# Decoder layer on eight cores: banks of the attention loop's side products, v's bias terms in fp32, softmax sums gathered alone

## The diff under test

- Side products no longer share one bank. Those that VectorE reads take their turn with the scores in a ring of four banks; those that ScalarE reads take their turn with the transposed scores in a ring of three. Each waits for the product that last held its bank.
- v's bias terms stay in fp32 (`chunk_in` becomes fp32 too): `dve_split_all` is gone. The v projection stands in steps -6 and -4, two row tiles each.
- The unnormalized context is no longer gathered on TensorE. ScalarE writes the even heads, scaled, straight into `ctx_T`, VectorE adds the odd heads, and TensorE gathers the softmax sums only.
- The maximum over v's weights stands ahead of the first `y` of k; that over o's weights is taken in four pieces in four steps; GpSimd scales v's and o's weights in four pieces.
- Some side products, weight sums and roundings stand in other steps; the sums of three FFN pieces move from ahead of the loop into it.

```diff
...
         chunk_of = keep("chunk_of", [P, S], BF16)
-        split = keep("split", [P, CB + 6])
-        chunk_in = keep("chunk_in", [P, 4, S], BF16)
+        split = keep("split", [P, CB + 2 + 4 * CB])
+        chunk_in = keep("chunk_in", [P, 4, S])
...
@@ -236,11 +237,14 @@
 
 
 
-        def dve_weight_scale(dve, i, w_raw):
+        def dve_weight_max(dve, i, w_raw, ks=slice(0, KD)):
+
+            dve.wait_ge(E(f"raw_in_{WEIGHTS[i]}"), 16)
+            link(dve, dve.tensor_reduce(am[:, ks], w_raw[:, ks], AX.X, ALU.max, apply_absolute_value=True))
+
+        def dve_weight_scale(dve, i):
 
             w = WEIGHTS[i]
-            dve.wait_ge(E(f"raw_in_{w}"), 16)
-            link(dve, dve.tensor_reduce(am[:], w_raw, AX.X, ALU.max, apply_absolute_value=True))
             link(dve, dve.tensor_scalar(s_col[w][:], am[:], 1.0 / QMAX, TINY, ALU.mult, ALU.max))
             dve.reciprocal(rs[:, i, :], s_col[w][:]).then_inc(E("rs_done"), 1)
...
-        def dve_split_all(dve, i):
-
-            whole, rest, high, middle = b_tmp[:, i % 2, 0, :], b_tmp[:, i % 2, 1, :], b_bf[:, i % 2, 0, :], b_bf[:, i % 2, 1, :]
-            dve.wait_ge(E("split0"), i + 1)
-            dve.wait_ge(E("split_in"), 16)
-            link(dve, dve.tensor_scalar(high, whole, split[:, CB:CB + 1], None, ALU.mult))
-            link(dve, dve.tensor_tensor(rest, whole, high, ALU.subtract))
-            link(dve, dve.tensor_scalar(middle, rest, split[:, CB + 1:CB + 2], None, ALU.mult))
-            dve.tensor_tensor(bias_parts[WEIGHTS[i]][:], rest, middle, ALU.subtract).then_inc(E("split_low"), 1)
-
...
-            s_bank, st_bank, pv_bank = psum[0:3], psum[3:6], psum[6]
...
             MISC_AT = {8 * g - 2: ("nm", g) for g in range(NG)}
-            MISC_AT.update({-1: ("q", 1), 0: ("k", 1), 15: ("q", 2), 17: ("k", 2), 29: ("q", 3), 31: ("k", 3)})
+            MISC_AT.update({-1: ("q", 1), 0: ("k", 1), 17: ("q", 2), 19: ("k", 2), 29: ("q", 3), 31: ("k", 3)})
             MISC_AT.update({min(16 * ct + 23, STEPS + LAG + 1): ("ctx", ct) for ct in range(KD)})
-            MISC_AT.update({2: ("attn", 0), 4: ("attn", 1), 7: ("attn", 2), 9: ("attn", 3)})
-            MISC_AT.update({11: ("turned", 0), 13: ("turned", 1), 18: ("turned", 2), 20: ("turned", 3)})
-            MISC_AT.update({26: ("rows", 3), 10: ("total", 0), 33: ("total", 1)})
...
+            MISC_AT.update({2: ("attn", 0), 4: ("attn", 1), 8: ("attn", 2), 10: ("attn", 3)})
+            MISC_AT.update({12: ("turned", 0), 13: ("turned", 1), 16: ("turned", 2), 18: ("turned", 3)})
+            MISC_AT.update({26: ("rows", 3), 15: ("total", 0), 33: ("total", 1)})
+            LEAD = {-AHEAD: ("rows", 2), 2 - AHEAD: ("bias", 2)}
+            READ_BY_ACT = [("attn", i) for i in range(KD)] + [("turned", i) for i in range(KD)] + [("rows", 3)]
+            READ_BY = {"s": lambda i: ("max", i + 1), "t": lambda i: ("exp", i + 1), "bias": lambda i: ("split0", i + 1),
+                       "nm": lambda i: ("nm_added", i + 1), "q": lambda i: ("y", 2 * i + 1), "k": lambda i: ("y", 2 * i + 2),
+                       "ctx": lambda i: ("ctx_rec", i + 1), "total": lambda i: ("ws", i + 1),
                        "turned": lambda i: ("turned", i + 1), "attn": lambda i: ("attn_T", i + 1),
-                       "rows": lambda i: ("row_out", 2)}
...
-
-                at = ORDER.index(n)
-                if at:
-                    what, i = MISC_AT[ORDER[at - 1]]
+                       "rows": lambda i: ("row_out", i - 1)}
+            d_order, a_order = [], []
+            for n in range(-AHEAD, STEPS + LAG + 9):
+                if n % 2 == 0:
+                    d_order += [("s", m) for m in (n + AHEAD, n + AHEAD + 1) if m < STEPS]
+                    a_order += [("t", m) for m in (n, n + 1) if 0 <= m < STEPS]
+                for job in (LEAD.get(n), MISC_AT.get(n)):
+                    if job:
+                        (a_order if job in READ_BY_ACT else d_order).append(job)
+
+            def ring_of(job):
+                return (a_order, A_RING) if job in a_order else (d_order, D_RING)
+
+            def bank_of(*job):
+
+                order, ring = ring_of(job)
+                return ring[order.index(job) % len(ring)]
+
+            def pe_free(pe, *job):
+
+                order, ring = ring_of(job)
+                at = order.index(job)
+                if at >= len(ring):
+                    what, i = order[at - len(ring)]
                     name, count = READ_BY[what](i)
                     pe.wait_ge(E(name), count)
 
 
-            SUM_AT = dict(zip((2, 4, 6, 8, 10, 20, 22, 24, 26, 29, 31), range(5, LOOPED)))
+            SUM_AT = dict(zip((0, 1, 3, 5, 7, 10, 12, 14, 20, 22, 24, 27, 29, 31), range(2, LOOPED)))
             SUM_AT.update(zip((68, 69), range(LOOPED, LOOPED + 2)))
-            ROUND_AT = dict(zip((12, 14, 16, 18, 21, 23, 25, 27, 35, 37, 39, 41, 43, 45, 47, 49), range(LOOPED)))
-
-            W_V_AT, W_O_AT, O_SCALED_AT, X_AGAIN_AT = -5, 33, 29, 36
+            ROUND_AT = dict(zip((16, 18, 20, 22, 24, 26, 28, 30, 36, 38, 40, 42, 44, 46, 48, 50), range(LOOPED)))
+
+            W_V_AT, W_O_AT, O_SCALED_AT, X_AGAIN_AT = -7, 33, 29, 36
...
@@ -431,7 +443,7 @@
                 for k in range(KD):
                     pe.matmul(bank, n_T[:, k, tok], w_int["v"][:, k, :], start=k == 0, stop=False)
                 for j in range(4):
-                    last = pe.matmul(bank[:, block_of(j)], chunk_in[:, j, tok], bias_parts["v"][:], start=False, stop=j == 3)
+                    last = pe.matmul(bank[:, block_of(j)], chunk_in[:, j, tok], b_tmp[:, 0, 0, :], start=False, stop=j == 3)
                 last.then_inc(E("v_mm"), 1)
...
-                if m - 2 > 0:
-                    pe.wait_ge(E("max"), m - 2)
-                pe.matmul(s_bank[m % 3], heads_of["q"][g % 4][row_tile(j), qt * P:(qt + 1) * P], heads_of["k"][g % 4][row_tile(j), :],
+                pe_free(pe, "s", m)
+                pe.matmul(bank_of("s", m), heads_of["q"][g % 4][row_tile(j), qt * P:(qt + 1) * P], heads_of["k"][g % 4][row_tile(j), :],
                           start=True, stop=True).then_inc(E("s_mm"), 1)
...
                     dve.wait_ge(E("nm_mm"), g - 1)
-                dve.tensor_reduce(neg_max[:, g % 2, qt, at:at + 1], s_bank[m % 3], AX.X, ALU.max, negate=True).then_inc(E("max"), 1)
...
                     pe.wait_ge(E("nm_added"), g + 1)
-                if n - 2 > 0 and a == 0:
-                    pe.wait_ge(E("exp"), n - 2)
+                if a == 0:
+                    pe_free(pe, "t", n)
                 kt = 2 * part + a
-                return pe.matmul(st_bank[n % 3][:, a * TQ:(a + 1) * TQ], heads_of["k"][g % 4][row_tile(j), kt * P:(kt + 1) * P],
+                return pe.matmul(bank_of("t", n)[:, a * TQ:(a + 1) * TQ], heads_of["k"][g % 4][row_tile(j), kt * P:(kt + 1) * P],
...
-                act.activation(probs[:, 2 * part:2 * part + 2, j, :], st_bank[n % 3].rearrange("p (a t) -> p a t", t=TQ),
+                act.activation(probs[:, 2 * part:2 * part + 2, j, :], bank_of("t", n).rearrange("p (a t) -> p a t", t=TQ),
                                    ACT.Exp).then_inc(E("exp"), 1)
...
                 for j in range(GH):
-                    at = (HD + 1) * (2 * GH * (g // 2) + 2 * j + g % 2)
+                    at = (HD + 1) * (2 * GH * (g // 2) + 2 * j + g % 2) - HD * (g % 2)
...
@@ -520,35 +531,39 @@
             def act_pv(act, g):
                 act.wait_ge(E("pv_mm"), KT * (g + 1))
                 if g // 2 > 0:
-                    act.wait_ge(E("ctx_mm"), g // 2)
+                    act.wait_ge(E("sums_mm"), g // 2)
+                    act.wait_ge(E("ctx_sum"), g // 2)
+                if g % 2 == 0:
+                    act.wait_ge(E("v_scale"), 2)
+                    act.activation(ctx_T[:, g // 2, :], pv_bank[:, 0:TQ], ACT.Copy, scale=v_scale[:, 0, g // 2:g // 2 + 1]).then_inc(E("ctx_half"), 1)
                 act.copy(pv_sb[:, g % 2, :], pv_bank[:, 0:TQ]).then_inc(E("pv"), 1)
 
-            def sums_bank(ct):
-                return s_bank[0] if ct == KD - 1 else misc
-
-            def pe_ctx(pe, ct, half_of):
+            def dve_v_scale(dve):
+                dve.wait_ge(E("parity_in"), 16)
+                dve.wait_ge(E("rs_done"), 3)
+                for h in range(2):
+                    dve.tensor_scalar(v_scale[:, h, :], s_col["v"][:], parity[:, h:h + 1], None, ALU.mult).then_inc(E("v_scale"), 1)
+
+            def pe_ctx(pe, ct):
 
                 pe.wait_ge(E("pv"), 2 * ct + 2)
-                if half_of == 1 and ct == KD - 1:
-                    pe.wait_ge(E("max"), STEPS)
-                bank = sums_bank(ct) if half_of == 1 else misc
                 for h in range(2):
-                    last = pe.matmul(bank[:, half_of * TQ:(half_of + 1) * TQ], gather[:, 2 * half_of + h, :], pv_sb[:, h, :],
-                                     start=h == 0, stop=h == 1)
-                last.then_inc(E(("ctx_mm", "sums_mm")[half_of]), 1)
```

(132 more changed lines are left out.)

5 lines of the change are left out of this document (1 added, 4 removed).

## The computation

```python
# attention (quantized projections), H = 512, HEADS = 32, HEAD_DIM = 16, CHUNK = 64
WQ, WK, WV, WO = (_quant_weight(w).T for w in (q_weight, k_weight, v_weight, o_weight))
    # s = max|w| over the last axis / 7;  clip(round(w / s), -8, 7) * s
result, ch_bias, n = _chunk_decompose(x.reshape(bsz * tgt, H))
    # per chunk of 64 rows: subtract (max + min) / 2 of each channel, int4 with a scale by group
def proj(w_orig, w_dq_t, b):
    y = result @ w_dq_t + ch_bias @ w_orig.T
    return y.reshape(-1, H)[:n] + b
Q = (proj(q_weight, WQ, q_bias) * 16 ** -0.5).reshape(bsz, tgt, 32, 16)
K, V = proj(k_weight, WK, k_bias), proj(v_weight, WV, v_bias)   # shaped alike
probs = softmax(einsum('bqhd,bkhd->bhqk', Q, K), axis=-1)
ctx = einsum('bhqk,bkhd->bqhd', probs, V).reshape(bsz * tgt, H)
r2, cb2, n2 = _chunk_decompose(ctx)
x = _layernorm(x + r2 @ WO + cb2 @ o_weight.T + o_bias)
# cross term: energy of ctx_1024 with itself, softmax, x mixed by it
attention = softmax(query @ key.T, axis=-1)
x = _layernorm(x + einsum('bln,bmn->blm', x, attention))
# FFN: Hadamard turns, int8 activations, ternary weights (scale = mean|w|)
x = _layernorm(x + h_bitlinear(silu(h_bitlinear(x, w_gate)) * h_bitlinear(x, w_up), w_down))
```

## Where the time went without the edit

| | |
|---|---|
| time, median of 2 runs | 257.3 us (256.54 to 258.05) |
| profiled execution | 258.28 us, span of the slowest core 256.4 us |
| spans of the 8 cores | 251.8 to 256.4 us |
| TensorE matmul busy | 197.7 us (77%) |
| VectorE busy | 172.1 us (67%) |
| ScalarE busy | 122.0 us (48%) |
| GpSimd busy | 88.8 us (35%) |
| granted TensorE clock, mean per core | 0.904 to 0.922 |

### Profiler output for the unedited kernel

How to read it: one execution, slowest core, us unless ns; L and a number is a source line. 1 busy time by engine, 2 the same in 40 slices (tenths; PEclk the granted TensorE clock), 3 DMA queues, 4 the chain that set the end, 5 groups by cost and what they waited for, 6 DMA issues and landing times. The chain is left out here.

```text
span 256.4 us, 3822 instructions; the slowest of 8 cores (251.8 to 256.4 us)
## 1 busy us (share of the span) xinstructions
PE 197.7 (77%) x1422; PEld 117.4 (46%) x1422; DVE 172.1 (67%) x324; ACT 122.0 (48%) x233; POOL 88.8 (35%) x88
## 2 busy tenths in 40 slices
PE   0009658681699989957779879987989899999971
PEld 0007322430145555633435435536545588849640
DVE  1999997749707456765998897356775564418863
ACT  0200644380036994734765335365993698601510
POOL 0297121299101055990729990000001950000000
PEclk9999988655579999977999998999599999999999
DMA  5999999910220005464022665000000003330011
GB/s 147 245 353 301 287 321 325 310 42 0 80 86 1 3 0 166 110 219 166 0 84 77 208 210 164 3 0 0 0 3 0 1 6 110 95 119 3 0 41 42
DMA packets 14056, 27.73 MB, mean 108 GB/s; under 512 B 1747, under 2 KB 5203, under 8 KB 14038
## 3 DMA queue, kind: packets, MB, share of 16 engines
q1 hardware_dynamic: 14038, 27.49, 34.4%
HBM read 24.86 MB, written 0.52 MB: 99 GB/s over the span
## 5 line engine op out<-in xcount | busy, mean ns | idle before, releaser
L471 DVE TENSOR_REDUCE neg_max<-banks 128x1 f32<-128x512 f32 x64 | 42.4, 682 | 21.8 <-PE banks L459 21.7
L459 PE MATMUL banks<-k_heads,q_heads 32*128 32x512 f32 x128 | 46.5, 730 | 10.4 <-DVE neg_max L471 9.7
L504 ACT ACTIVATE probs<-banks 128x512 f32<-128x512 f32 x64 | 36.3, 602 | 34.2 <-PE banks L494 34.2
L494 PE MATMUL banks<-q_heads,k_heads 32*128 32x256 f32 x256 | 39.0, 416 | 0.0
L585 POOL TENSOR_SCALAR f_raw<-f_raw,f_rec 128x1024 f32<-128x1024 f32 x24 | 27.9, 1168 | 11.7 <-DVE f_rec L580 11.7
L562 ACT ACTIVATE f_dump<-f_raw 128x1024 bf16<-128x1024 f32 x24 | 25.4, 1061 | 2.9 <-PEq L722 2.9
L494 PEld LDWEIGHTS banks<-q_heads,k_heads 32*128 32x128 f32 x256 | 23.9, 192 | 3.6 <-issue 1.2
L459 PEld LDWEIGHTS banks<-k_heads,q_heads 32*128 32x128 f32 x128 | 12.9, 206 | 25.5 <-issue 16.7
L516 PE MATMUL banks<-probs,v_st 128*32 128x256 f32 x256 | 20.9, 402 | 1.8 <-ACT pv_sb L524 0.9
L593 POOL TENSOR_SCALAR f_int_all<-f_raw 128x1024 bf16<-128x1024 f32 x16 | 16.9, 1055 | 1.4
L1105 POOL TENSOR_TENSOR rstd<-vare,half 128x1 f32<-128x1 f32 x2 | 1.1, 548 | 43.9 <-DVE vare L1368 43.9
(11 more groups left out here) (230 smaller groups left out, 401.6 us busy)
## 6 DMA issues: line engine op xcount, KB each, us to landing
f_raw<-in_ffn_dram SPq DMA_DIRECT2D x24, 512.0 KB, 5.1
f_raw<-hy SPq DMA_DIRECT2D x16, 128.0 KB
f_int_all<-in_xT_dram SPq DMA_DIRECT2D x4, 256.0 KB, 4.6
f_int_all<-in_q_dram SPq DMA_DIRECT2D x1, 1024.0 KB, 9.0
f_int_all<-in_k_dram SPq DMA_DIRECT2D x1, 1024.0 KB, 11.6
f_int_all<-in_qT_dram SPq DMA_DIRECT2D x1, 1024.0 KB, 13.7
f_int_all<-in_kT_dram SPq DMA_DIRECT2D x1, 1024.0 KB, 14.3
f_raw<-in_v_dram SPq DMA_DIRECT2D x1, 1024.0 KB, 13.9
```

Of the source, the lines that this page charges most:

```text
L459: pe.matmul(s_bank[m % 3], heads_of["q"][g % 4][row_tile(j), qt * P:(qt + 1) * P], heads_of["k"][g % 4][row_tile(j), :], start=True, stop= ...
L471: dve.tensor_reduce(neg_max[:, g % 2, qt, at:at + 1], s_bank[m % 3], AX.X, ALU.max, negate=True).then_inc(E("max"), 1)
L494: return pe.matmul(st_bank[n % 3][:, a * TQ:(a + 1) * TQ], heads_of["k"][g % 4][row_tile(j), kt * P:(kt + 1) * P], heads_of["q"][g % 4][ro ...
L504: act.activation(probs[:, 2 * part:2 * part + 2, j, :], st_bank[n % 3].rearrange("p (a t) -> p a t", t=TQ), ACT.Exp).then_inc(E("exp"), 1)
```

## Measured

Faster: a run takes 4.1% less time than it did.

The changed kernel takes 247.7 us (median of 11 runs, 245.24 to 249.22) against 258.0 us for the kernel before, measured beside it. The ratio is 0.959, with a 95% interval of 0.956 to 0.962: 4.1% faster. The forecast was 245.8 us with a range of 239 to 252.5 us. In some executions the cores of one die are granted a lower clock and the time is longer, and the ratios leave these out.

A forecast was written before the change was run, and what follows sets the result against it. TensorE was taken to bound the loop, but to be held by waits and a falling clock around v's projection and the first gather. Terms summed to about -13 us, taken as -11.5: 245.8 us, range 239 to 252.5 us.

The forecast's parts named there:

- splitting v's bias into three bfloat16 parts: Before the attention loop: without this split, v matmuls fill TensorE's 7.32 us idle gap; net gain 5 us.
- v's row scales: At the v projection: they no longer hold TensorE for 2.33 us; 1.5 us more gained.
- denser work: Around the v projection: fuller TensorE work should lift its clock earlier; no separate size given.
- fp32 bias matmuls: At v's bias terms: they cost about 5 us more at half clock, half of that at full.
- the first gather: In the loop: rings and o's weight maximum in pieces should return about 5 us there.
- the second gather: In the loop: rings and pieces should return 2 us there.
- gathering sums alone: At the context gathers: drops half the gather matmuls, 2.08 of 4.1 us at the first; perhaps 3 us over all.
- three more weight sums on ScalarE: Early in the loop: ScalarE, busy 9.50 of 10 us, receives them; scores wait for exponentials, charged 3 to 4 us.
- taken off 1.5 us: Whole kernel: the sum of about -13 us was taken as -11.5 because waits tend to reappear elsewhere.
- worst case: Whole kernel: fp32 matmuls add 5 us, ScalarE sums 4 us, clock falls elsewhere, ending at 263 us; slower by over 2%: 0.05.

## Looking back

### Why the prediction was right, and where its steps were not

The forecast was 245.8 us, faster by over 2%; the kernel took 247.7 us beside 258.0 us, 0.959 of it.

**The main cause is the wait at v's bias terms, and it was named.** The forecast said that splitting v's bias into three bfloat16 parts held VectorE's maxima and so TensorE's scores for 7.3 us, and that v's row scales held TensorE for another 2.33 us. With v's part of the change alone (fp32 bias terms, earlier projection, earlier weight maximum) the old kernel fell from 258.1 to 249.0 us, a ratio of 0.963, where the whole change gives 0.959. With only the split taken away it fell to 251.5 us, a ratio of 0.977. So the split is worth about 6 us and the rest of v's part about 3 us more.

**Its size was put too low.** The forecast took 5 us for the split and 1.5 us for the row scales, 6.5 us net; v's part alone brought 9.1 us, and the term that is off is the second, about 3 us in place of 1.5. The forecast said that denser work should lift the clock earlier, but gave that no size. Before the change TensorE was at its lower level, 1.2 GHz, for 27.3 us between 44 us and the first exponential, in the median of the cores; with only the split taken away for 17.1 us; with v's whole part for 6.0 us. Behind the 2.33 us wait for the row scales TensorE stayed at the low clock: core 1 was granted 0.50 from 50 to 62 us with the wait left in, and 0.89 and then 1.00 without it. That the wait is the cause is likely but not shown, since three of the eight cores were at 0.50 from 50 to 56 us without it too, and part of it came back as a longer wait for k's heads (0.73 to 2.04 us on core 1). The earlier place of the projection is not needed for most of this: with v put back to step -2 in the changed kernel four runs took 244.8 to 250.2 us, median 249.0, and the first exponential came at 64.2 us in the one that was profiled, against 67.4 us. What is left for the 3 us is the earlier weight maximum, together with two smaller moves of v's part: two of the cross attention's products (`energy`) stand later in TensorE's list, and v's bias terms are made one step earlier. None of the three was tried by itself.

**The charge for fp32 was about right.** The forecast put fp32 bias matmuls at 5 us more at half clock and half of that at full. They take 1.91 us a tile at the low clock and 1.05 us at the full one, about 5.1 us for the four tiles of core 5, one of them at the low clock, against about 2.0 us for the bfloat16 ones before: 3.1 us more.

**Why the split was so long.** The timeline of the kernel before, core 1, with GpSimd's rows between VectorE's:

```profile
55.81 4.65 POOL L694 TENSOR_TENSOR f_int_all<-turned 128x1024 f32<-128x1024 f32 x2
...
56.91 0.29 DVE L295 TENSOR_TENSOR b_tmp<-banks,b_tmp 128x128 f32<-128x128 f32 x1
...
58.28 2.33 DVE L316 TENSOR_TENSOR b_tmp<-b_tmp,b_bf 128x128 f32<-128x128 f32 x1
60.53 4.64 POOL L694 TENSOR_TENSOR f_int_all<-f_int_all 128x1024 f32<-128x1024 f32 x2
60.64 2.32 DVE L317 TENSOR_SCALAR b_bf<-b_tmp,split 128x128 bf16<-128x128 f32 x1
62.99 2.33 DVE L318 TENSOR_TENSOR bias_parts_v<-b_tmp,b_bf 128x128 bf16<-128x128 f32 x1
```

The last three operations of the split, on 128x128 elements in SBUF, took 2.33, 2.32 and 2.33 us; an operation of the same shape that reads PSUM (`banks`) took 0.29 us just before. GpSimd was mixing the attention tiles in pairs of 4.65 and 4.64 us, 2.32 us each, back to back. Each of the three took as long as one GpSimd operation, and each ended within 0.15 us of the end of one. The operation of 0.29 us ran beside GpSimd as well, and was not lengthened. In the Trainium skill, SBUF — State Buffer, section "SBUF: two separate sides", VectorE and GpSimd share a pair of SBUF ports as an exclusive lock: a VectorE instruction in a two-port mode, or with two SBUF inputs beside a GpSimd instruction that reads SBUF, needs that pair, and whichever of the two starts second waits until the other's whole instruction is done. By that rule, the trace agrees: VectorE advanced in steps of 2.33 us beside GpSimd's 2.32 us, and the operation that takes one input from PSUM went through in 0.29 us. No run here moved GpSimd's work away, so this cause of the length is read from the rows and not tested.

**The loop: right in direction, too high in size.** The forecast expected 10 us from the loop (5 at the first gather, 2 at the second, 3 from gathering sums alone) less 3 to 4 us. Between the first and the last gather 5.1 us came, 58.5 to 53.4 us. With the rings undone, all side products in one shared bank again, the same stretch took 56.4 us, so the ring of four has 3.0 us of it. The maximum in pieces, the single gather and the moved sums and roundings together have the rest, about 3 us against the 59.4 us of the kernel with v's part alone. They were not separated, and so the forecast's 2 us for the second gather and 3 us for gathering sums alone have no measured counterpart.

**The loss was forecast, but its cause was wrong.** The forecast charged 3 to 4 us early in the loop to three more weight sums on ScalarE. The stretch from the first exponential to the first gather did grow by 4.1 us, 33.6 to 37.7 us. But with those sums moved back ahead of the loop it took 41.0 us and the kernel 249.5 us, 1.8 us slower; and with the sums left in the loop and the cross attention tiles moved from ScalarE's ring of three to VectorE's ring of four it took 33.1 us and the kernel 242.3 us. The ring of three, once side products stand in it, is the cause. A cross attention tile takes one of three turns, so the transposed scores behind it wait for the exponential two steps back instead of three. On core 1 TensorE then waited 0.52, 0.51 and 0.28 us for exponentials, was busy for 2.21 of 3 us, and was granted 0.65 in the next 3 us. The starts of the exponentials show the same on all eight cores: the seventh came 10.5 to 11.7 us after the first, and 9.1 us with the tiles in the ring of four. The low clock itself is the smaller part of the 4.6 us between the two kernels: the median core was at it for 3.4 us in this stretch, which costs at most half of that, an estimate of 1.7 us; what is left, 2.9 us, is put down to the waits. So the forecast had the wait right (scores that wait for exponentials) and its reason wrong, and it took both rings for a gain. Against one shared bank the ring of four gains 1.9 and 3.0 us in the two stretches, and side products in the ring of three take 4.6 us back, which is why the kernel with one shared bank, 248.0 us, is as fast as the changed one.

**So the total came close by luck, because misses opposed each other**: v's part brought 2.6 us more than forecast, and everything else 1.3 us (249.0 to 247.7 us) where the forecast had 6.5 us; of the 13 us that its terms add up to it had taken off 1.5 us without naming a place. Its worst case, 263 us, does not follow from its own terms: 5 and 4 us on 257.3 us give 266.3 us.

**What stays open.** Why moving the sums ahead made the stretch longer by 3.3 us is not settled; the median core was at the low clock for 10.2 us in it, against 3.4 us in the changed kernel, with one wait of 1.32 us before. Nor was the loss of 1.1 us behind the last gather looked into, which is within the spread of the cores there.

### What to carry to other kernels

Ask of a ring of banks whether it is still deep enough for its fastest user after the newcomers have joined: here side products in a ring of three that ran in step with the exponentials cost 4.6 us, as much as the ring of four saved (4.9 us), while all of them in the ring of four made the kernel 5.4 us faster than the changed one. When a change moves the time less than its parts should, cut the trace at landmarks and compare stages, since equal times hid a loss of 2.7 us and a gain of 3.0 us here. Price a wait of TensorE with what the clock does behind it, and read it on all cores: the kernel that kept a wait of 2.33 us was at the low level for 17.1 us in the median core, the one without it for 6.0 us, though that one had other moves as well and its cores ranged from 3.4 to 17.3 us.

### What the runs showed of the hardware that was not expected

The cores of one execution, under the same program, differ in how long they stay at the low clock. Core 1 and core 6 of the changed kernel (sum, PE, PEld, DVE, ACT, POOL, clock, DMA):

```profile
46.00:56.00 10.00, 10.00 (x65) 4.27 (x63) 5.10 (x10) 4.61 (x9) 7.16 (x8) 0.50 0.51 163
```

```profile
46.00:56.00 10.00, 8.48 (x76) 4.09 (x76) 5.63 (x10) 5.16 (x10) 9.39 (x9) 0.88 0.76 259
```

Core 1 was busy for the whole 10 us and was granted 0.50; core 6 was busy for 8.48 us at 0.88. Up to the first exponential the cores of this kernel were at the low level for 3.4 to 17.0 us, and that stretch took 65.4 to 71.0 us. From the first to the last gather all eight took 53.4 or 53.5 us. The spans of its cores spread as much, 240.2 to 245.9 us, and since the time is that of the slowest core, the spread at this one early place shows in it. Before the change seven of eight cores had 27.3 us at the low level and the spread was 1 us: the old kernel was slow there on all of them.
